# Moving the last elementwise pass of the FFN output from VectorE to GpSimd

**Trace summary.** One profiled execution on the slowest core, in us unless ns is written; L12 is line 12 of the kernel. 1 busy time (PEld: TensorE's weight loads), 2 busy tenths in 40 slices (PEclk: granted clock), 3 DMA queues, 4 the chain that ended last, 5 costly groups with the idle time before them and its releaser, 6 DMA issues.

```text
span 1675.6 us, 23346 instructions; the slowest of 8 cores (1669.8 to 1675.6 us)
## 1 busy us (share of the span) xinstructions
PE 1350.7 (81%) x8667; PEld 847.6 (51%) x8672; DVE 1221.1 (73%) x1224; ACT 515.8 (31%) x1001; POOL 121.9 (7%) x187
## 2 busy tenths in 40 slices
PE   0338456699999847399999999999999999999964
PEld 0224233255454426267657657656756755765721
DVE  2556779176878331878888888888889889889852
ACT  2782332134343213123213313313312322321300
POOL 1120009900000000000000000000000000000000
PEclk9998558599999968699999999999999999999987
DMA  9879235054656647002122122112112112112212
GB/s 187 210 218 200 86 113 168 9 183 167 218 180 232 220 143 260 18 26 73 39 91 80 46 77 89 51 64 89 51 64 89 63 52 101 56 47 89 76 51 75
DMA packets 50159, 182.27 MB, mean 109 GB/s; under 512 B 5400, under 2 KB 7808, under 8 KB 45952
## 3 DMA queue, kind: packets, MB, share of 16 engines
q1 hardware_dynamic: 38160, 152.47, 27.5%
q0 software_dynamic: 11888, 28.31, 7.2%
HBM read 141.96 MB, written 50.33 MB: 115 GB/s over the span
## 4 chain that ended last, share of the span: by engine, by line
PE 49%; DVE 19%; DVEq 10%; DMA 7%; POOL 5%; ACT 3%; issue 3%; SPq 3%; ACTq 0%; POOLq 0%
PE psA L761 19%; PE psB L779 12%; POOL dwdg L471 5%; DVEq L864 5%; PE psA L632 4%; DVE acc_t L882 3%; PE psA L656 3%; PE psB L656 3%; DMA xa_t<-x 3%; DMA xt<-x 3%; DVE xi_t L871 2%; DVE am L865 2%; DVE hq_t L907 2%; DVE xi_t L874 2%; DVE s_t L931 1%
## 5 line engine op out<-in xcount | busy, mean ns | idle before, releaser
L779 PE MATMUL psB<-WpjT,hq_t 128*128 128x512 bf16 x2048 | 470.2, 391 | 14.7 <-DVE th_t L925 14.7
L761 PE MATMUL psA<-xqT_t,WfcT 128*128 128x256 bf16 x4096 | 454.6, 274 | 3.6 <-ACT xqT_t L1220 2.8
L761 PEld LDWEIGHTS psA<-xqT_t,WfcT 128*128 128x128 bf16 x4096 | 402.7, 98 | 56.1 <-issue 4.3
L779 PEld LDWEIGHTS psB<-WpjT,hq_t 128*128 128x128 bf16 x2048 | 204.4, 100 | 262.8 <-issue 43.0
L1230 ACT ACTIVATE h_t<-psA,bfc_t 128x256 f32<-128x256 f32 x512 | 214.5, 471 | 313.4 <-PE psA L761 304.0
L882 DVE TENSOR_REDUCE acc_t<-h_t 128x256 f32<-128x2048 f32 x64 | 235.9, 3687 | 54.4 <-ACT h_t L1230 51.6
L907 DVE TENSOR_TENSOR hq_t<-h_t,acc_t 128x2048 int16<-128x2048 f32 x64 | 146.5, 2289 | 40.7 <-PE psB L779 38.5
L1220 ACT CAST xqT_t<-psA 128x512 bf16<-128x512 f32 x64 | 34.4, 589 | 352.3 <-PE psA L745 352.3
L835 DVE TENSOR_REDUCE wam<-wst 128x64 f32<-128x2048 f32 x32 | 94.5, 2952 | 0.5 <-issue 0.5
L471 POOL TENSOR_SCALAR dwdg<-I128b_sb,dw_t 128x128 bf16<-128x128 bf16 x112 | 80.7, 759 | 99.0 <-PE psB L591 99.0
L911 DVE TENSOR_TENSOR hq_t<-hq_t,scb_t 128x2048 bf16<-128x2048 int16 x64 | 78.4, 1225 | 6.2 <-issue 0.4
(11 more groups left out here) (131 smaller groups left out, 1373.9 us busy)
## 6 DMA issues: line engine op xcount, KB each, us to landing
xt<-x SPq DMA_DIRECT2D x32, 512.0 KB, 4.3
wst<-wpjP SPq DMA_DIRECT2D x16, 1024.0 KB, 5.6
wst<-wfcP SPq DMA_DIRECT2D x16, 1024.0 KB, 5.7
s_s<-s_ring POOLq DMA_DIRECT2D x32, 512.0 KB, 3.6
xa_t<-x SPq DMA_DIRECT2D x32, 512.0 KB, 3.6
s_t<-s_s SPq DMA_DIRECT2D x32, 512.0 KB, 4.6
x_t<-x SPq DMA_DIRECT2D x32, 512.0 KB, 5.6
out<-s_t SPq DMA_DIRECT2D x32, 512.0 KB, 2.6
```

What stands on the lines that cost most here:

```text
L761: last = e.matmul(psA.ap()[:, 512 * (q % 4) + TT * r: 512 * (q % 4) + TT * r + TT], WfcT.ap()[:, 1024 * t + 128 * s:1024 * t + 128 * s + 128],
L779: last = e.matmul(bankB(2 * a + nh), hq_t.ap()[:, TT * t + 128 * a:TT * t + 128 * a + 128], wp4[:, 8 * nh:8 * nh + 8, t, :], start=(t == 0 ...
```

**Timings so far.**

| | before |
|---|---|
| median of 3 runs | 1679.96 us (1678.6 to 1717.7) |
| profiled execution, own time | 1676.96 us |
| its span, slowest core | 1675.6 us (cores 1669.8 to 1675.6) |
| PE busy | 1350.7 us, 81% |
| DVE busy | 1221.1 us, 73% |
| ACT busy | 515.8 us, 31% |
| POOL busy | 121.9 us, 7% |
| store `out<-s_t`, issue to landing, median | 2.6 us |
| load `s_t<-s_s`, the same | 4.6 us |
| load `x_t<-x`, the same | 5.6 us |
| chain that ended last, by engine | PE 49%, DVE 19%, DVE's queue 10%, DMA 7%, POOL 5% |

**Task.**

```python
x = L0_attn_hidden_states
xn = _layernorm(x, axis=-1)
s = _L0_attn_ref(xn, ...)                  # rfft over chunks of 64, attention, conv, irfft
# FFN: both inputs of each matmul are block quantized (blocks of 32 along K)
#   h = gelu(quant(xn) @ quant(w_fc).T + b_fc)          1024 -> 4096
#   y = quant(h) @ quant(w_proj).T + b_proj             4096 -> 1024
g = _silu(_L0_ffn_ref(xn, ...))
x = x + s * g
return x
```

**Change tried.** The addition of x to the gated product is issued on POOL. DVE signals `v_v2` after the pass before it, POOL waits for that and signals `p_out`, and the store and tanh wait for `p_out` where they waited for `v_out`.

```diff
-    v_out = sem("v_out")
+    v_v2 = sem("v_v2")
+    p_out = sem("p_out")
...
     def store_out(e, n):
-        e.wait_ge(v_out, n + 1)
+        e.wait_ge(p_out, n + 1)
...
         e.wait_ge(ss_st[0], 16 * NSUB // 2)
         e.wait_ge(ss_st[1], 16 * NSUB // 2)
+        for n in range(NSUB):
+            e.wait_ge(v_v2, n + 1)
+            e.tensor_tensor(s_t.ap(), s_t.ap(), x2_t.ap(), op=AluOpType.add) \
+                .then_inc(p_out, 1)
...
     def dve_v(e, n):
         e.scalar_tensor_tensor(s_t.ap(), s_t.ap(), nmr_t.ap()[:, n:n + 1], th_t.ap(),
-                               op0=AluOpType.add, op1=AluOpType.mult)
-        e.drain()
-
-    def dve_o(e, n):
-        e.tensor_tensor(s_t.ap(), s_t.ap(), x2_t.ap(), op=AluOpType.add) \
-            .then_inc(v_out, 1)
+                               op0=AluOpType.add, op1=AluOpType.mult).then_inc(v_v2, 1)
+        e.drain()
...
-                    if q == 5:
-                        dve_o(e, n)
...
-                    if q == 13:
-                        dve_o(e, n + 1)
...
             dve_v(e, n)
-            dve_o(e, n)
...
     def act_th(e, n):
         e.wait_ge(v_y, n + 1)
         if n >= 1:
-            e.wait_ge(v_out, n)
+            e.wait_ge(p_out, n)
```

**Effect.** Change in run time: -1.6%.

| | before | after |
|---|---|---|
| median | 1679.57 us (4 runs) | 1651.60 us (4 runs, 1651.17 to 1652.23) |
| ratio, 95% interval | | 0.9836 [0.9816, 0.9855] |
| profiled execution, own time; span, slowest core | 1676.96 us; 1675.6 us | 1652.23 us; 1650.7 us |
| DVE busy | 1221.1 us | 1182.2 us |
| POOL busy | 121.9 us | 197.6 us |

The kernel is 28 us faster. (One run of the kernel before, at 1717.7 us, was in a slower state of the chip with a lower granted clock, and the ratio leaves it out.) Three groups by line of the page after: the two TensorE matmuls of the FFN (L784 was L779, L766 was L761) and the new POOL pass. The last columns are count, busy us, mean ns, idle time before.

What follows compares the result with a forecast made beforehand. TensorE was taken to pace the steady FFN loop, held once per pair of token tiles by VectorE. 1680 us, less 14 for shorter waits, plus 3 in the tail, gave 1669 us, range 1652 to 1684.

Steps and rivals of the forecast that it cites:

- the likeliest case: Whole kernel: 14 us less in the loop, 3 us back at the end, 1669 us, no gain from TensorE's clock counted.
- The place of the gain: FFN loop: only each pair's second addition counts, before the second transposes; the first, before a gelu wait, is worth nothing.
- The shorter waits: TensorE's wait before each pair's second transposes: 1.0 us net less per pair, times 14 pairs, 14 us less.
- POOL's pass: POOL's addition of 1024 elements per partition: estimated at 2.25 us, about 1.1 us more than now with the handover.
- the later store and reload: After POOL's addition in the loop: about 1.2 us of slack before the pass needing the reload swallows most of the delay.
- The tail: After the FFN loop: three additions in series, each 1.1 us slower on POOL, give 3 us back.
- the clock term of the sum: The 32 matmuls behind TensorE's wait: sparing their slow start, 1.7 us each time, saves another 20 us; one chance in seven.

**Why the prediction was wrong.**

The measured time, 1651.6 us, lies just under the range given (1652 to 1684), and the gain of 28 us is two and a half times the 11 us forecast. The main cause: once per pair of token tiles TensorE waits for VectorE to quantize x, and with one pass of 1.23 us gone from VectorE's work ahead of that point, TensorE's clock no longer falls to 1.2 GHz behind the wait. It fell behind 81 of 104 such waits (13 on each of 8 cores) in the kernel before and behind 2 of 104 in the kernel after. That brought 16.4 us by itself, and the likeliest case had it at zero.

**The place of the gain: right.** The forecast was that only the second addition of each pair counts, since it lies between the third quarter of the gelu output and the transposes that TensorE waits for. With that addition alone on POOL the kernel took 1650.6 us, the same as with both. With both on POOL and a useless pass of the same length on VectorE in its place it took 1684.7 us, with 1681.1 us for the kernel before beside it. So POOL's doing the work brings nothing; VectorE's being free does.

**The shorter waits: right.** The forecast was 1.0 us net per pair, 14 times, 14 us. On the mean of 8 cores the wait fell from 2.76 to 1.68 us. It occurs 13 times, as the first of the 14 pairs has no output tiles to finish and no wait; 13 times 1.08 us give 14.0 us, so the agreement to the digit is luck.

**POOL's pass: right in size, in part by luck.** It was put at 2.25 us by a line through POOL's passes of 1 and 128 elements; it takes 2.36 us. These were two different operations, and 1024 lies far beyond both. That the later store and reload would find slack also held: on the slowest core VectorE waited for a reload twice in the 815 us of the steady iterations, 1.1 us in all, and the longest such wait on any core was 0.90 us. The Trainium skill (GPSIMD Engine Reference, section 3.1) has POOL's add 1.96 times as long as VectorE's for 2048 elements; for 1024 this trace has 2.36 to 1.23 us, 1.92 times.

**The tail: near.** Behind the steady iterations three additions stand in series with the rest, and their slower form was to cost 3 us. Each costs 1.2 us more (the last tanh waits 6.73 us for it instead of 5.54), and this part of the kernel took 98.3 us instead of 94.6 on the mean of 8 cores: 3.7 us.

**The failed step: the clock term of the sum.** The prediction saw that the 32 matmuls behind the wait took 8.75 us where 7.07 us was to be had, and wrote that if the shorter wait also spared the slow start "another 20 us would go; I give that one chance in seven". Its sum took the slow start as given as long as a wait remained. The rows say otherwise: behind waits of 1.68 us on average the clock fell 2 times in 104, behind 2.26 us (with a useless pass of half the length put on VectorE) 51 times, behind 2.76 us (the kernel before) 81 times. The chance was the error. The price had the right order: 16.4 us measured for 20, although 14 times its own 1.7 us is 24; the rest is that the clock had not fallen behind every wait before. The range did not even hold the case that the prediction named, as 1669 less 20 is 1649 us. The trace of before held a hint: behind one wait of 2.66 us on the same core the 32 matmuls took 7.07 us, so the fall was already not certain at that length. A sum with 14 us of waits, 16 us of clock and 3 us of tail would have given 1653 us.

That the clock is the larger part of the gain is shown and not only argued: with VectorE left as it was and eight useless matmuls put into TensorE's wait, the kernel before went from 1681.1 to 1662.2 us, and its clock fell behind none of the 104 waits.

What stays open is what decides, behind two waits of the same 2.16 us, that the clock falls once and not the other time.

**What to carry to other kernels.**

Where an engine's wait precedes matmuls that run slower than the same ones elsewhere, read the granted clock of that stretch by windows: a shortening of the wait may be worth more than its own length, here 31 us for 14 of shorter waits. Count over all cores and repetitions how often the clock falls behind waits of each length before pricing it as constant. And of passes on a busy engine, only those between the last wait for input and the point that the critical engine waits for are worth moving: one of two moved additions made the whole difference. Filling the wait with useless matmuls is a cheap test of the clock's share.

**What the runs showed of the hardware that was not expected.**

TensorE's clock fell to the lower level behind waits of only 2 to 3.3 us, and not behind each: it fell or held behind equal waits of 2.16 us in one execution on one core, and that cost 1.68 us or nothing. Of the changed kernel's 104 waits, two brought the fall, one of 1.98 us and one of 2.60. With eight matmuls put into the wait, so that 0.91 to 1.38 us of idle time were left, it fell behind none of 104.

POOL's addition slows when VectorE reads two inputs from SBUF beside it, and VectorE's does not. Beside a block maximum (one input) it takes 2.36 us. With a useless VectorE pass of two inputs put beside it, it took 2.86 us where that pass was 0.69 us long (128x512), and 3.39 us where it was 1.23 us long (128x1024):

```profile
1221.16 1.23 DVE L977 TENSOR_TENSOR th_t<-th_t,bpj_t 128x1024 f32<-128x1024 f32 x1
1221.21 3.39 POOL L483 TENSOR_TENSOR s_t<-s_t,x_t 128x1024 f32<-128x1024 f32 x1 [12.09 <-DVE s_t L940]
```

The useless pass kept its 1.23 us. The Trainium skill (GPSIMD Engine Reference, section 8) names this contention for VectorE instructions with two SBUF inputs; this trace agrees, with 1.0 us added to POOL's pass. In the changed kernel the neighbour in the steady iterations is a reduction with one input, and all 256 of POOL's passes took 2.34 to 2.37 us.
